# GpSimd's order of work in the sorting stage of a graph layer: the product first, the row offsets after it

## The edit

In GpSimd's loop of the first stage, `shift` is done one round later than its `moments`, behind the `unit` of that round. The loop has one round more for the last `shift`. No instruction is added or taken away.

```diff
-            for g in range(ND + 1):
+            for g in range(ND + 2):
                 if g + 2 < NG:
                     unit(g + 2)
-                moments(g)
-                shift(g)
+                if dense(g - 1):
+                    shift(g - 1)
+                if dense(g):
+                    moments(g)
```

## The computation

```python
h = jnp.maximum(_layernorm(x, axis=-1), 0.0)          # x: 50000 x 128, float32
rowEmb, colEmb = h[src], h[dst]                       # 50000 edges, sorted by dst
q = (rowEmb @ qW).reshape(-1, 4, 32)
k = (colEmb @ kW).reshape(-1, 4, 32)
v = (colEmb @ vW).reshape(-1, 4, 32)
expAtt = jnp.exp(jnp.clip(jnp.einsum('ehd,ehd->eh', q, k), -10.0, 10.0))
attNorm = jax.ops.segment_sum(expAtt, src, num_segments=50000)[src]
res = ((expAtt / (attNorm + 1e-08))[:, :, None] * v).reshape(-1, 128)
return x + jax.ops.segment_sum(res, src, num_segments=50000)
```

## The kernel as it stood

| what | value |
|---|---|
| time, median of 3 | 961.77 us (961.41 to 961.95) |
| time of the profiled execution | 963.9 us |
| its span | 962.2 us |
| mean granted TensorE clock | 0.985 |
| PE / DVE / ACT / POOL busy | 865.5 / 889.6 / 804.2 / 668.8 us |
| 25 to 265 us: PE / DVE / ACT / POOL busy | 225.87 / 238.47 / 226.47 / 162.01 us |
| 301 to 962 us: PE / DVE / ACT / POOL busy | 606.36 / 597.24 / 544.33 / 490.49 us |

### Profiler output for the unedited kernel

The page is one execution under the profiler, slowest core; times in us unless marked ns, Lnnn a source line. Parts: engine busy times, 40 slices in busy tenths (PEclk is TensorE's granted clock), DMA queues, the critical chain, the costliest instruction groups (busy, mean ns, idle before and its releaser), DMA issues.

```text
span 962.2 us, 26821 instructions
## 1 busy us (share of the span) xinstructions
PE 865.5 (90%) x6056; PEld 732.8 (76%) x6056; DVE 889.6 (92%) x3111; ACT 804.2 (84%) x2450; POOL 668.8 (70%) x964
## 2 busy tenths in 40 slices
PE   4999999999965999998999999999999999999997
PEld 1677777777754888877888878888887888888886
DVE  8999999999988899999999989999999888888887
ACT  2999999999993888888888888888888888888885
POOL 3766666666623777777777777777777777777772
PEclk9999999999995999999999999999999999999998
DMA  3788888888853566666666666666666666666663
GB/s 116 245 295 291 285 298 284 295 288 292 297 216 117 143 177 174 168 169 173 170 172 167 165 172 170 168 171 168 171 170 166 181 173 175 172 173 174 171 176 95
DMA packets 199471, 188.60 MB, mean 196 GB/s; under 512 B 21585, under 2 KB 172489, under 8 KB 199415
## 3 DMA queue, kind: packets, MB, share of 16 engines
q1 hardware_dynamic: 183063, 154.43, 51.9%
q0 software_dynamic: 16352, 33.52, 14.6%
HBM read 110.98 MB, written 76.89 MB: 195 GB/s over the span
## 4 chain that ended last, share of the span: by engine, by line
issue 29%; POOL 23%; PE 22%; DVE 10%; ACT 9%; DMA 5%; POOLq 0%; ACTq 0%; DVEq 0%
POOL a_h L920 23%; PE p_q L785 7%; PE p_rank L741 6%; DMA a_h<-h_rows,a_idx 5%; ACT n_h L705 3%; ACT n_q L694 3%; PE p_hT L773 2%; PE p_tab L762 2%; PE p_rank L1103 1%; ACT a_off L1043 1%; ACT n_hT L689 1%; DVE t_left L844 1%; PE p_q L1076 1%; DVE t_slots L841 1%; PE p_tab L1094 1%
## 5 line engine op out<-in xcount | busy, mean ns | idle before, releaser
L920 POOL DMA_INDIRECT a_h<-h_rows,a_idx x495 | 475.7, 961 | 150.9 <-issue 143.5
L1037 ACT ACTIVATE a_T<-p_tab 128x512 f32<-128x512 f32 x256 | 152.8, 597 | 64.9 <-PE p_tab L1097 53.9
L1076 PEld LDWEIGHTS p_q<-a_res,a_hot 128*98 128x98 f32 x1024 | 139.4, 165 | 35.2 <-DVE a_mean L991 9.7
L1076 PE MATMUL p_q<-a_res,a_hot 128*98 128x132 f32 x1024 | 159.2, 278 | 7.7 <-DVE a_res L997 5.5
L1043 ACT ACTIVATE a_off<-iota_f,place_col 128x98 f32<-128x98 f32 x512 | 161.9, 367 | 4.8 <-DVE place_col L938 4.8
L705 ACT ACTIVATE n_h<-n_x,n_bias,n_rstd 128x128 f32<-128x128 f32 (+1 forms) x392 | 160.3, 481 | 0.4 <-POOL n_bias L594 0.4
L1086 PE MATMUL p_hT<-a_q,a_T 98*128 98x128 f32 x1024 | 157.2, 276 | 0.7 <-ACT a_T L1037 0.7
L1094 PE MATMUL p_tab<-ident,a_h 128*128 128x128 f32 x512 | 104.8, 286 | 45.6 <-DMA a_h<-h_rows,a_idx 33.3
L1086 PEld LDWEIGHTS p_hT<-a_q,a_T 98*128 98x128 f32 x1024 | 136.1, 192 | 1.6 <-ACT a_T L1037 1.1
L1103 PE MATMUL p_rank<-kv_w,a_T 128*128 128x256 f32 x512 | 132.6, 382 | 0.0
L1103 PE MATMUL p_tab<-kv_w,a_T 128*128 128x256 f32 x512 | 131.7, 380 | 0.0
(11 more groups left out here) (124 smaller groups left out, 1541.2 us busy)
## 6 DMA issues: line engine op xcount, KB each, us to landing
a_q<-q_rows SPq DMA_DIRECT2D x256, 98.0 KB
a_x<-in_x SPq DMA_DIRECT2D x255, 98.0 KB
out<-a_out SPq DMA_DIRECT2D x255, 98.0 KB
n_x<-in_x SPq DMA_DIRECT2D x48, 512.0 KB, 4.2
h_rows<-n_h SPq DMA_DIRECT2D x48, 512.0 KB, 5.0
q_rows<-n_q SPq DMA_DIRECT2D x48, 512.0 KB, 5.7
a_h<-h_rows,a_idx POOLq DMA_INDIRECT x495
n_x<-in_x SPq DMA_DIRECT2D x1, 384.0 KB
```

Of the source, the lines that this page charges most:

```text
L920: pool.indirect_dma_start(a_h[:, b, j, :], None, h_dram, bass.IndirectOffsetOnAxis(ap=columns_now[:, at + j:at + j + 1], axis=0)).then_inc ...
L1037: act.activation(a_T[:, bh % 2].rearrange("p a b -> p (a b)"), p_aT[bh % 2][:], ACT.Relu).then_inc(sa_Tc, 1)
L1076: last = pe.matmul(p_sum[0:BUCKET, j * W:(j + 1) * W], a_hot[:, bp, j, :], a_res[:, c, j, :], start=True, stop=True)
```

## A guess before measuring

TensorE's matmuls and ScalarE's copy of `n_q` were taken to bound the first stage: nothing in its middle, perhaps 0.5 us back at its ends, 0.1 to 0.3 lost at the start; 961.4 us, 8 in 10 between 958.5 and 963.3.

## Measured

About level: a run takes 0.13% more time than it did.

| | kernel before | kernel after |
|---|---|---|
| time, median of 22 runs each | 962.81 us (961.41 to 965.11) | 964.40 us (963.24 to 967.22) |
| profiled execution / its span | 963.9 / 962.2 us | 963.3 / 961.6 us |
| 25 to 265 us: PE / DVE / ACT / POOL busy | 225.87 / 238.47 / 226.47 / 162.01 us | 232.40 / 231.36 / 228.40 / 171.75 us |
| start of the squeeze (its first search for the largest eight) | 277.8 us | 279.2 us |

The ratio after to before is 1.0013, 95% interval 1.0007 to 1.0018: the change costs about 1.3 us, between 0.7 and 1.7. The two profiled executions differ the other way by 0.6 us. One execution scatters by some 4 us, so the delay is not read from their spans but from the stage that the change touches: counted from the start of the span, the squeeze, which follows that stage, begins 1.37 us later.

A forecast was written before the change was run, and what follows sets the result against it.

The forecast's parts named there:

- The pace of the middle: First stage's steps of about 5.4 us: TensorE's four matmul groups and ScalarE's copy of `n_q` set it; nothing changes there.
- VectorE's `e_one` was said to be held by GpSimd's product: First stage: `e_one` freed saves about 0.3 us a step, 14 us in 46 steps, mostly returning as VectorE's waiting.
- `n_bias` was said to cost ScalarE 0.1 us a step: First stage: `n_bias` comes about 1.7 us later, near 155.85, wanted at 155.83; 0.35 us of idle time hides it.
- the term for the start: Start of first stage: first `n_bias` waits 2 us once for group 3's product, mostly hidden; 0.1 to 0.3 us lost.
- The 0.5 us that VectorE was to give back at the ends of the stage: First stage's two ends, where VectorE was said to lead: perhaps 0.5 us back.
- The rival for a slower kernel: First stage: `n_bias` 0.45 us or more later than reckoned, 40 steps each 0.1 us longer, 966 us; slower by over 0.2%: 0.13.
- The rival for a faster one: First stage: VectorE, busy 238 of 240 us, sets the steps; half of 14 us back, 955 us; faster by over 0.2%: 0.27.

## Afterwards

### Why the prediction was wrong

The forecast was 961.4 us, no change, with a small gain more likely than a loss. Measured were 964.40 us against 962.81 for the kernel before, a loss of 0.7 to 1.7 us. Of the 3.0 us between the forecast and the measured time, 1.0 is its starting point: it was reckoned from 961.77 us, the median of three runs, and 22 runs of the same kernel gave 962.81. The rest is the change: the forecast took 0.4 us off, and the medians of 22 runs differ by 1.6 us the other way (1.3 by the ratio).

The main cause: the offset `n_bias`, which ScalarE needs for its `n_h`, now stands behind GpSimd's product, and so behind VectorE's `e_hot` of the same step. In the first steps it ends 4.3 to 4.4 us after VectorE starts its reduction of the counts, where it ended 2.08 us after it. TensorE and ScalarE began the stage 0.95 us ahead of where they stand against VectorE in the steady steps, and lose most of that head start: ScalarE's first copy of `n_q` comes 0.97 us later and never catches up, as those two engines set the pace of all later steps. Of the 0.97 us, 0.73 are the head start alone, measured with the first `n_bias` back in its old place and TensorE at full clock; 0.24 came with TensorE's half clock. With the old order kept for the first ten groups alone this part was gone (0.02 us ahead of before), and with it kept wherever there is a head start the whole stage ended 0.10 us ahead of the kernel before, against 1.37 us behind.

- The pace of the middle was said to be set by TensorE's matmuls and one copy of ScalarE. Right: the step takes 5.43 us after and 5.42 before, and the chain of waits has the same lines.
- VectorE's `e_one` was said to be held by GpSimd's product, and to be worth nothing once freed. Right: it fell from 0.67 to 0.42 us, and VectorE now waits 0.16 us a step for TensorE's counts instead. With the new order in 20 steps only, none of them at a head start, the shorter `e_one` brought at most 0.1 us. In the kernel after the product ends just as `e_one` begins (156.67 and 156.64 us), and GpSimd's `n_bias` runs beside `e_one` instead. By the Trainium skill, SBUF — State Buffer, section "Who interferes with whom", a VectorE instruction with two inputs in SBUF contends with a GpSimd instruction that reads SBUF. The trace agrees: 0.67 to 0.42 us on the one, 0.20 to 0.49 us on the other.
- `n_bias` was said to cost ScalarE 0.1 us a step, hidden in 0.35 us of idle time. The mechanism was right and the size was off: it costs 0.2 us a step (from `n_hT` to `n_h` 0.69 us instead of 0.47), as `n_bias` itself takes 0.49 us beside `e_one`. It is hidden in the steady steps. Not in two short ones: TensorE leaves four matmuls out there, the step takes 4.97 us instead of 5.42, ScalarE has no idle time, and the same step takes 5.18 us after. The 0.2 us at each of them, 0.4 in all, were not in the sum.
- The step that failed is the term for the start: the first `n_bias` was to be 2 us late "once, mostly hidden behind VectorE's first steps", 0.1 to 0.3 us. It was 2.24 us late (it ended at 21.64 instead of 19.40 us), close to the estimate; but VectorE's steps hid nothing, as they are not what the end hangs on. TensorE and ScalarE are, and they lost 0.97 us. Nor was it once: with the first `n_bias` alone in its old place the second one made ScalarE wait 0.63 us and the first copy 0.73 us late, and with the first two in their old place the third one made the second copy 0.54 us late.
- TensorE's half clock was not thought of. Its wait grew to 2.89 us, and from 23 to 26 us the granted clock was 0.50 (1.2 GHz). With the first `n_bias` alone back in its place the clock stayed at 1.00 and the first copy was 0.73 us late instead of 0.97: 0.24 us of the 0.97 come with it. With the first alone late and all others in their old place, the same idle time and a half clock that fell on more of TensorE's work cost 1.19 us. The Trainium skill, TensorE: Matmul & The Clock Gate, section "What's actually happening", has the same two levels, half rate when idle and full rate when busy. What that lone wait of 2.9 us would cost at full clock was not measured. An estimate: the work behind it takes 2.63 us at full clock in the kernel before, so TensorE would have come to its next transposes at 26.01 us, against 26.19 in the kernel before, and the wait would have cost about nothing. So the first `n_bias` may well have been hidden as forecast, had the clock held; the second was not.
- The 0.5 us that VectorE was to give back at the ends of the stage did not come. Its steps after the start grew from 5.17 to 5.37 us, and at the end of the stage its last reduction waits 1.23 us for TensorE's counts, where it had waited 1.05: at that end it is TensorE that VectorE waits for, in both kernels.
- The rival for a slower kernel, each of 40 steps 0.1 us longer, fell: the delay stands still from group 1 to 12, 13 to 28, and from 29 on. The rival for a faster one, that the steps are really VectorE's, fell too: in the 20 steps with a shorter `e_one` and no head start to lose, 0.25 us each would be 5 us, and at most 0.1 us came.

### What to carry to other kernels

A step in the steady state tells what a change costs or brings per step, but not what it costs once. Where an engine that sets the pace has a head start at the beginning, or at an irregular step, a new dependence on a slower-starting engine takes it away, and here nothing gave it back. A long first wait can also cost more than its length lets one expect, where the engine that waited goes on at half clock. So beside one steady step, lay out the first steps and the odd ones (a short step, a step with extra work), and ask there who waits last. A delay of this size is found by lining up the starts of one instruction over all steps of both traces: it shows at once whether the cost is per step or in jumps, even where the whole time scatters by more than the effect.

### What the runs showed of the hardware

- After one idle gap of TensorE of 2.89 us the granted clock was 0.50. In the kernel before, where gaps at the same place were 0.49 to 0.74 us, it stayed at 1.00. Eight 128-column products went from 0.64 to 1.06 us. Two kernels with the same gap (2.89 us) had their first copy 0.97 and 1.19 us late; they differ in the second `n_bias` and in when the clock fell.
- Contention between VectorE and GpSimd moved rather than went away: `e_one` 0.67 to 0.42 us on VectorE, `n_bias` (128x8) 0.20 to 0.49 us on GpSimd. The second of these stands ahead of ScalarE, which sets the pace, and the first does not.
